# Reordering the last VectorE steps, and splitting a bias row, in a cross-attention and quantised feed-forward kernel

## What was changed

VectorE's `finish` of tile 11 and the inversion of tile 14's step are called before `gated` of tile 15, no longer behind it. The bias, multiplied before as one f32 row, is split by GpSimd into a high part (rounded to fp32r) and the rest, and TensorE multiplies the two parts in turn as fp32r.

```diff
-        bias_row = sb("bias_row", [1, 32])
+        bias_row = sb("bias_row", [1, 32], F32R)
+        bo_parts = sb("bo_parts", [1, 2, D], F32R)
...
+            pool.wait_ge(o_in, 32)
+            pool.tensor_copy(bo_parts[:, 0, :], bo_sb[:, :]).then_inc(bo_split, 1)
+            pool.wait_ge(bo_split, 1)
+            pool.tensor_tensor(bo_parts[:, 1, :], bo_sb[:, :], bo_parts[:, 0, :].bitcast(F32),
+                               ALU.subtract).then_inc(bo_split, 1)
             invert_std(0)
...
             finish(LAST - 5, 0)
             magnitude_h(LAST - 1, 0)
+            finish(LAST - 4, 1)
+            invert_step_h(LAST - 1, 0)
             gated(LAST, 1)
-            invert_step_h(LAST - 1, 0)
             magnitude_h(LAST, 1)
-            finish(LAST - 4, 1)
             step_last_h()
             invert_step_h(LAST, 1)
...
-                            last = pe.matmul(o[0:32, :], bias_row[:, :], bo_sb[:, :], start=False, stop=True)
+                            pe.wait_ge(bo_split, 2)
+                            for part in range(2):
+                                last = pe.matmul(o[0:32, :], bias_row[:, :], bo_parts[:, part, :], start=False,
+                                                 stop=(part == 1))
```

More of the change, by code:

```diff
@@ L168, in build @@
         a_done, a_hi_done, a_lo_done = sem("a_done"), sem("a_hi_done"), sem("a_lo_done")
+        bo_split = sem("bo_split")
         bw_done, bw_hi_done, bw_lo_done = sem("bw_done"), sem("bw_hi_done"), sem("bw_lo_done")
@@ L314, in _ @@
             pool.memset(probs[:, :, HC * P:PAD], 0.0).then_inc(consts_set, 1)
-            pool.memset(bias_row[:, :], 0.0).then_inc(consts_set, 1)
+            pool.memset(bias_row[:, :].bitcast(F32), 0.0).then_inc(consts_set, 1)
             pool.memset(ones[:, :], 1.0).then_inc(consts_set, 1)
@@ L319, in _ @@
             pool.memset(probs[:, :, HC * P + 2 * TAIL:HC * P + 2 * TAIL + 1], 1.0).then_inc(consts_set, 1)
-            pool.memset(bias_row[:, 2 * TAIL:2 * TAIL + 1], 1.0).then_inc(consts_set, 1)
+            pool.memset(bias_row[:, 2 * TAIL:2 * TAIL + 1].bitcast(F32), 1.0).then_inc(consts_set, 1)
             def invert_std(g):
```

## The computation

```python
x = x + xattn(layernorm(x), ctx, Wq, Wk, Wv, Wo, bo)     # softmax attention, 8 heads of 64; out @ Wo + bo
z = layernorm(x)
g = act_quant(z) @ weight_quant(w_gate).T                # activations: 8-bit steps by the row's largest magnitude
u = act_quant(z) @ weight_quant(w_up).T                  # weights: -1, 0, 1 times a scale
h = square(relu(g)) * u                                  # 1024 columns
x = x + act_quant(h) @ weight_quant(w_down).T
```

## Where the time went without the edit

| what | value |
|---|---|
| median of 3 runs | 146.82 us (146.29 to 148.64) |
| profiled execution: its time / its span | 147.08 us / 144.6 us |
| PE busy | 131.7 us, 91% of the span |
| DVE busy | 123.4 us, 85% |
| ACT busy | 119.1 us, 82% |
| POOL busy | 107.6 us, 74% |
| chain that ended last, by engine | PE 25%, DVE 16%, ACT 6%, issue 3%, POOL 1% |
| bias product (L1047), 1x256 f32 | 4 records, 374 to 398 ns, between 20.0 and 29.2 us |

### Profiler output for the unedited kernel

One profiled execution on the slowest core, in us unless ns is written; L12 is line 12 of the kernel. 1 busy time (PEld: TensorE's weight loads), 2 busy tenths in 40 slices (PEclk: granted clock), 3 DMA queues, 4 the chain that ended last, 5 costly groups with the idle time before them and its releaser, 6 DMA issues.

```text
span 144.6 us, 3126 instructions
## 1 busy us (share of the span) xinstructions
PE 131.7 (91%) x942; PEld 106.2 (73%) x942; DVE 123.4 (85%) x277; ACT 119.1 (82%) x392; POOL 107.6 (74%) x154
## 2 busy tenths in 40 slices
PE   4998999999999999999998998965779999999682
PEld 4986969889999999999998876522445565555571
DVE  0159689897897999997999959799999999999972
ACT  3039997999999999989998997697769999997640
POOL 7038224678979999999985989398678988987530
PEclk9999999999999999999999999999999999999999
DMA  4999999800000000000000000020334664566523
GB/s 125 284 342 394 389 367 371 301 6 7 0 0 2 0 7 0 0 0 5 0 2 0 5 0 0 0 65 8 73 75 113 152 154 128 128 164 146 151 78 103
DMA packets 22065, 14.98 MB, mean 104 GB/s; under 512 B 14305, under 2 KB 20642, under 8 KB 22050
## 3 DMA queue, kind: packets, MB, share of 16 engines
q1 hardware_dynamic: 21842, 14.68, 34.1%
q10 hardware_dynamic: 208, 0.12, 0.4%
HBM read 9.29 MB, written 2.10 MB: 79 GB/s over the span
## 4 chain that ended last, share of the span: by engine, by line
PE 25%; DVE 16%; ACT 6%; issue 3%; POOL 1%; DVEq 0%; POOLq 0%
PE twin L1187 13%; PE twin L1221 7%; ACT expd L502 4%; DVE h_amax L919 3%; DVE h_sb L915 2%; PE twin L1168 1%; DVE stats L724 1%; PE twin L1087 1%; DVE twin L683 1%; DVE pt_lo L703 1%; DVE h_sb L907 1%; DVE w_q L742 1%; DVE h_unit_down L844 1%; POOL h_rounded L390 1%; PE twin L1158 1%
## 5 line engine op out<-in xcount | busy, mean ns | idle before, releaser
L502 ACT ACTIVATE expd<-twin,exp_bias,rstd 128x77 f32<-128x77 f32 x128 | 51.5, 455 | 1.4 <-DVE exp_bias L693 1.3
L1187 PE MATMUL twin<-w_q,xq_t 128*128 128x512 bf16 x112 | 27.9, 379 | 4.5 <-DVE h_sb L915 2.9
L502 ACT ACTIVATION_READ_ACCUMULATOR expd<-twin,exp_bias,rstd 128x1 f32 x128 | 31.3, 245 | 0.0
L390 POOL TENSOR_SCALAR h_rounded<-h_sb,h_mul 128x1024 f32<-128x1024 f32 (+1 forms) x16 | 17.6, 1103 | 7.7 <-DVE h_mul L932 6.9
L333 POOL TENSOR_TENSOR probs<-expd,inv_sum 128x512 f32<-128x512 f32 x16 | 16.8, 1052 | 8.3 <-DVE inv_sum L698 8.2
L1087 PE MATMUL twin<-bw_hi,pt_hi 128*128 128x256 f32 x80 | 20.4, 290 | 0.4 <-DVE x_sb L718 0.4
L1187 PEld LDWEIGHTS twin<-w_q,xq_t 128*128 128x128 bf16 x112 | 9.4, 97 | 15.0 <-issue 5.2
L1087 PE MATMUL twin<-bw_lo,pt_hi 128*128 128x256 f32 x80 | 19.8, 283 | 0.0
L919 DVE TENSOR_REDUCE h_amax<-h_sb 128x1 f32<-128x1024 f32 x16 | 19.4, 1215 | 0.0
L578 ACT ACTIVATE g_sq<-g_relu 128x1024 f32<-128x1024 f32 x14 | 14.8, 1059 | 4.8 <-DVE h_sb L915 4.7
L915 DVE TENSOR_TENSOR h_sb<-twin,g_sq 128x1024 f32<-128x1024 f32 x14 | 17.0, 1217 | 0.0
(11 more groups left out here) (125 smaller groups left out, 307.4 us busy)
## 6 DMA issues: line engine op xcount, KB each, us to landing
xt_sb<-x_t SPq DMA_DIRECT2D x4, 512.0 KB, 10.3
x_sb<-x SPq DMA_DIRECT2D x8, 256.0 KB, 8.8
out<-x_sb SPq DMA_DIRECT2D x16, 128.0 KB, 2.1
w_sb<-wg_t SPq DMA_DIRECT2D x1, 1024.0 KB, 10.4
w_sb<-wu_t SPq DMA_DIRECT2D x1, 1024.0 KB, 14.1
w_sb<-wd_t SPq DMA_DIRECT2D x1, 1024.0 KB, 15.4
wq_sb<-wq_t SPq DMA_DIRECT2D x1, 512.0 KB, 5.5
wo_sb<-wo SPq DMA_DIRECT2D x1, 512.0 KB
```

Of the source, the lines that this page charges most:

```text
L390: pool.tensor_scalar(h_rounded[:, u, 0:n], h_sb[:, u, 0:n], h_mul[:, u:u + 1], MAGIC, ALU.mult, ALU.add).then_inc(hr_done, 1)
L502: last = act.activation(expd[:, u, h * CTX:(h + 1) * CTX], ps[:, col:col + CTX], ACT.Exp, bias=exp_bias[:, u, h:h + 1], scale=rstd[:, bass ...
L1187: last = pe.matmul(ff_place(t, kind)[:, f * HF:(f + 1) * HF], xq_t[:, u, k, :], w_q[:, 2 * kind + k, f * HF:(f + 1) * HF], start=(k == 0), ...
```

## Expected

The prediction took the tail's hand-overs between VectorE, GpSimd and TensorE as the bound, every later step waiting on them. Tail +0.5 us and bias products 0 to -0.1 us led to 147.2 us, range 146.3 to 148.0.

## On the chip

The kernel now needs 0.93% more time.

| what | before | after |
|---|---|---|
| median of the first comparison, 4 runs each | 146.62 us | 147.69 us |
| profiled execution: time / span | 147.08 / 144.6 us | 147.61 / 145.1 us |
| start of the finish of tile 10 to start of the last finish | 8.09 us (133.77 to 141.86) | 8.54 us (133.75 to 142.29) |
| first VectorE statistics to the finish of tile 10 | 119.81 us (from 13.96) | 119.86 us (from 13.89) |

The ratio of the first comparison was 1.0093, 95% interval 1.0048 to 1.0138. A second one, with 12 runs of the new kernel and 17 of the old, gave 1.003 (1.000 to 1.006); it stands under the experiments. The medians are over all runs; the ratios leave out the runs of a slower state, in which the span is about 2 us longer, but for one of the new kernel in the first comparison (148.88 us).

What follows compares the result with a forecast made beforehand.

Steps and rivals of the forecast that it cites:

- The tail: End of the kernel, where VectorE, GpSimd and TensorE hand over tiles 14 and 15: forecast sum +0.5 us.
- the wait for tile 11: VectorE, after tile 14's magnitude, waits for tile 11's output product, delaying the product of tile 15: 0.25 us.
- hand-over of about 0.04 us: VectorE, tile 15: magnitude depends directly on product, nothing between them covers the hand-over; about 0.04 us.
- The gain for tile 14: GpSimd's rounding and TensorE's transposes of tile 14, and tile 13's output product, about 0.5 us earlier, ending in a wait.
- GpSimd's half: GpSimd's last rounding, moved by 0.5 us to end near 140.04, holds TensorE's second half of the transposes.
- Nothing behind the last inversion has slack: After GpSimd's last rounding, TensorE's last two products and the last finish follow without slack; last inversion 0.5 us late.
- The bias parts: Split bias: GpSimd pays an estimated 1.1 us within 1.42 us idle before rstd; net effect 0 to -0.1 us.
- The 0.3 us saved per batch on TensorE: Bias products on TensorE: perhaps 0.3 us saved a batch, though VectorE and ScalarE set the pace there.

## Looking back

### Why the prediction was right

The main cause: the new order puts two calls ahead of VectorE's product of tile 15, the finish of tile 11 (adding its output product to x) and the inversion of tile 14's step. The first of them waits for TensorE's product of tile 11, and the product of tile 15 starts at 136.00 instead of 135.29 us. About 0.5 us of this is the work of the two calls, which no longer stands behind the product. The wait, and the direct succession of product, magnitude and step, remain: the last inversion comes at 138.74 instead of 138.31, and since nothing behind it has slack, the last finish starts 0.45 us later, counted from the finish of tile 10. With the new order alone, the stretch from the finish of tile 10 to the last finish is 8.54 us as with the whole change, against 8.09 before; with the bias parts alone it is 8.10.

- **The time was said to be 147.2 us, 0.4 above the 146.8 before.** It was 147.69 us in the first four runs, where the kernel before had 146.62, and 147.42 in twelve more, against 146.78. The ratio of the larger comparison, 1.003 (1.000 to 1.006), is the forecast one; that of the first, 1.009, is three times as far from 1.
- **The tail was said to lose 0.5 us; it lost 0.45.** The forecast put the inversion for tile 14 at 135.95, the product of tile 15 at 136.06, the last inversion at 138.80 and the end of GpSimd's last rounding at 140.04. Measured were 135.93, 136.00, 138.74 and 139.98. The steps were worked out from durations of the trace, the wait for tile 11 and a hand-over of about 0.04 us between dependent instructions.
- **What the 0.45 us consist of.** Counted from the magnitude of tile 14 to the last inversion, VectorE needed 4.14 us before and 4.59 after, for the same six instructions. The output product of tile 11 ends after VectorE could go on: 0.26. The other part lies in the order itself. Before, an independent instruction stood behind the product of tile 15 and another behind its magnitude, and each started before its forerunner's recorded end: 1.14 us from start to start in both places. After, magnitude follows product and step follows magnitude, each waiting for the one before: 1.24 and 1.25 us. That is 0.10 and 0.11 more; the rest, -0.02 in all, lies in the small steps. The forecast had seen this part as a hand-over of about 0.04, but since it also counted the two instructions at their full lengths, its sum held the whole of it. The Trainium skill, on the page "VectorE: DVE Perf Modes", section "The DRAIN you can't avoid", says of eight chained copies that a semaphore behind each one cost nothing extra against one behind the last. This trace differs: an instruction that waits for its forerunner's result starts 0.10 to 0.11 us later, behind one of 1.21 us, than an independent one.
- **The gain for tile 14 was said to end in a wait; it did.** The transposes of tile 14 and the output product of tile 13 came 0.5 us earlier (137.48 and 137.94 instead of 137.98 and 138.44). TensorE then stood idle for 0.50 us ahead of the first half of tile 15's transposes, which VectorE rounds, and for 0.16 us ahead of the second, which GpSimd rounds. The forecast named GpSimd's half alone; that is the one that came last.
- **Nothing behind the last inversion has slack, as was said.** GpSimd's last rounding ended at 139.55 before and at 139.98 after; TensorE's weight loads for the second half of tile 15's transposes began at 139.60 and 140.03, 0.05 us behind it both times. Before, they had waited for it too, for about 0.07 us.
- **Why no simple half of the order helps.** Two chains meet at the last transposes, one through GpSimd's rounding of tile 14, one through VectorE's magnitude of tile 15, and in the kernel before they arrive within 0.1 us of each other, tile 15's last. With both calls behind the product of tile 15, VectorE waits for nothing, the last inversion is only 0.06 us late, but tile 14 is 0.39 us late, and the stretch is 8.40 us, 0.31 longer. With the inversion for tile 14 alone moved ahead, tile 14 is early, but VectorE waits 0.41 us for GpSimd's step of tile 14 ahead of the product of tile 15, and the stretch is 8.71 us. That the wait for tile 11 alone makes the loss is thus refuted.
- **The bias parts were said to bring 0 to 0.1 us; no gain shows.** The 0.3 us saved per batch on TensorE, for which no row was given, was too high: a bias product holds it for 0.35 us instead of 0.55, that is 0.2. The saving disappears twice within a few microseconds, into a wait of 0.17 us for ScalarE's exponentials and one of 0.16 us for VectorE's splitting. GpSimd's copy and subtraction lasted from 14.06 to 15.26 us, and rstd, the next step of GpSimd, still waited 0.22 us for VectorE behind them. With the bias parts alone the ratio of times was 0.9995 (0.9963 to 1.0027).
- **The size of the first comparison.** With four runs on either side it gave +0.93% (0.48 to 1.38%), three times what the trace can account for. With 12 and 17 runs it was +0.3% (0.0 to 0.6%), and 0.45 us of 146.8 are 0.31%. A part of the excess is one run of the new kernel of 148.88 us, whose span is 146.9 us against 144.9 to 145.1 for the other three: with three runs on either side, without it and without one of the old kernel of 148.64 us, the means (147.56 and 146.51 us) differ by 0.7%. The cause of the rest stays open. It does not show in the new kernel's spans: those of the three are like those of eleven later runs (mean 145.1 us).

### What to carry to other kernels

Before an instruction is moved ahead on an engine that runs in order, list what it waits for and ask what stands behind it: here a finish that waited for TensorE held back the product on which the last tile hung. Where two chains arrive nearly together at the end, an earlier arrival of one is worth nothing, and a delay of either is paid almost in full: 0.39 us on tile 14 cost 0.31, and 0.45 us on tile 15 cost 0.45. An independent instruction between two that depend on each other covers the hand-over from one to the other; taking two of them out of such places cost 0.21 us.

### What the runs showed of the hardware

Splitting one row of 256 numbers on GpSimd took as long as splitting 128 rows: 0.39 and 0.73 us for 1x256, against 0.39 and 0.73 us for 128x256 in the same trace. A bias product as two fp32r products held TensorE for 0.35 us, the single f32 product, which the trace shows as two records, for 0.55 us. A VectorE instruction that waited for the result of the 1.21 us instruction right ahead of it started 1.24 to 1.25 us after that one's start, an independent one 1.14 us after it.
